# Linear attention: the intra-chunk value product as three float32r products, with the split on ScalarE and GpSimd

### What is the reference?

```python
H, DK, DV, CHUNK = 8, 128, 128, 128
q, k, v = x @ Wq, x @ Wk, x @ Wv              # per head, in chunks of 128 tokens
causal = jnp.tril(jnp.ones((CHUNK, CHUNK), dtype=bool))

def step(S, qkv):
    qb, kb, vb = qkv
    attn = jnp.einsum('bhid,bhjd->bhij', qb, kb)
    attn = jnp.where(causal, attn, 0.0)
    o = jnp.einsum('bhij,bhjv->bhiv', attn, vb) + jnp.einsum('bhid,bhdv->bhiv', qb, S)
    S = S + jnp.einsum('bhid,bhiv->bhdv', kb, vb)
    return (S, o)
o = rmsnorm(o, out_norm_w)
return o @ Wo
```

### What does the change do?

The one float32 product of the tokens with the masked scores becomes three float32r products (high by high, high by low, low by high). ScalarE copies the masked scores to `AT_hi` in every step, behind `causal` and ahead of its copy of `yT`; GpSimd subtracts to get `AT_lo`, ahead of the root of its step. Once a row the same is done with the 128x512 tokens (`high_htok` in ScalarE's step 3, `low_htok` in GpSimd's step 4). The product waits for both halves. VectorE gets one more wait and no work.

```diff
--- before.py
+++ after.py
@@ -1543,6 +1543,9 @@
                 C_hi = sb("C_hi", [P, 2, NT - 1, D], f32r, at=st)
                 C_lo = sb("C_lo", [P, 2, NT - 1, D], f32r, at=st)
                 AT_sb = sb("AT_sb", [P, 2, 4, P], at=st)
+                AT_hi, AT_lo = sb("AT_hi", [P, 2, 4, P], f32r, at=st), sb("AT_lo", [P, 2, 4, P], f32r, at=st)
+                htok_hi = sb("htok_hi", [P, 2, NT, D], f32r, at=st)
+                htok_lo = sb("htok_lo", [P, 2, NT, D], f32r, at=st)
                 yT_hi, yT_lo = sb("yT_hi", [P, 2, 4 * P], f32r, at=st), sb("yT_lo", [P, 2, 4 * P], f32r, at=st)
                 junk = sb("junk", [P, 2, 4, DB], at=st)
                 ss = sb("ss", [P, 2, 4], at=st)
@@ -1555,6 +1558,8 @@
                 G_done, G_hi_ready, G_ready = sem("b_G_done", st), sem("b_G_hi_ready", st), sem("b_G_ready", st)
                 C_done, C_hi_ready, C_ready = sem("b_C_done", st), sem("b_C_hi_ready", st), sem("b_C_ready", st)
                 att_done, att_ready = sem("b_att_done", st), sem("b_att_ready", st)
+                att_hi_ready, att_lo_ready = sem("b_att_hi_ready", st), sem("b_att_lo_ready", st)
+                htok_hi_ready, htok_lo_ready = sem("b_htok_hi_ready", st), sem("b_htok_lo_ready", st)
                 y_done, y_hi_ready, y_ready = sem("b_yT_done", st), sem("b_yT_hi_ready", st), sem("b_yT_ready", st)
                 o_done = sem("b_o_done", st)
                 squares = sem("b_squares", st)
@@ -1564,6 +1569,7 @@
 
                 TR_AT, NORM_AT, HTOK_AT, Y_AT, C_AT = 2, 0, 1, 3, 7
                 COMBINE_AT, STATS_AT, RSTD_AT = (4, 5), 6, 6
+                HTOK_SPLIT_AT = 3
 
                 combine = Combine("b", st, 2)
 
@@ -1608,14 +1614,20 @@
                             g, i = group_chunk(s)
                             ps = bankY[s % 2]
                             four = ps[:, :].rearrange("p (h i) -> p h i", i=P)
-                            pe.wait_ge(att_ready, START + b * NS + s + 1)
+                            pe.wait_ge(att_hi_ready, START + b * NS + s + 1)
+                            pe.wait_ge(att_lo_ready, START + b * NS + s + 1)
+                            if g == 0 and i == 0:
+                                pe.wait_ge(htok_lo_ready, START + b + 1)
                             if i > 0:
                                 if g == 0 and i == 1:
                                     pe.wait_ge(C_ready, START + b + 1)
                                 tile = slice(i * P, (i + 1) * P)
                                 matmul3(four, C_hi[:, u, i - 1, :], C_lo[:, u, i - 1, :],
                                         G_hi[:, 4 * g:4 * g + 4, tile], G_lo[:, 4 * g:4 * g + 4, tile], stop=False)
-                            nc.tensor.matmul(four, ahead.htok_sb[:, u, i, :], AT_sb[:, s % 2, :, :], start=(i == 0),
+                            nc.tensor.matmul(four, htok_hi[:, u, i, :], AT_hi[:, s % 2, :, :], start=(i == 0),
+                                             stop=False)
+                            nc.tensor.matmul(four, htok_hi[:, u, i, :], AT_lo[:, s % 2, :, :], start=False, stop=False)
+                            nc.tensor.matmul(four, htok_lo[:, u, i, :], AT_hi[:, s % 2, :, :], start=False,
                                              stop=True).then_inc(y_done, 1)
 
                         def outputs(b, s):
@@ -1674,7 +1686,7 @@
 
                     @block.scalar
                     def _(act):
-                        begin(act, hi_ready, G_hi_ready, C_hi_ready, y_hi_ready, squares)
+                        begin(act, hi_ready, G_hi_ready, C_hi_ready, y_hi_ready, att_hi_ready, htok_hi_ready, squares)
 
                         def high_G(b, s):
                             act.wait_ge(G_done, START + b * HB + s + 5)
@@ -1686,6 +1698,17 @@
                             nc.scalar.activation(C_hi[:, u, :, :],
                                                  bankJ[:, 0:(NT - 1) * D].rearrange("p (k d) -> p k d", d=D),
                                                  ACT.Copy).then_inc(C_hi_ready, 1)
+
+                        def high_att(b, s):
+                            act.wait_ge(att_ready, START + b * NS + s + 1)
+                            act.wait_ge(y_done, START + b * NS + s - 1)
+                            nc.scalar.activation(AT_hi[:, s % 2, :, :], AT_sb[:, s % 2, :, :],
+                                                 ACT.Copy).then_inc(att_hi_ready, 1)
+
+                        def high_htok(b, u):
+                            act.wait_ge(ahead.htok, START + b + 1)
+                            nc.scalar.activation(htok_hi[:, u, :, :], ahead.htok_sb[:, u, :, :],
+                                                 ACT.Copy).then_inc(htok_hi_ready, 1)
 
                         def high_y(b, s):
                             act.wait_ge(y_done, START + b * NS + s + 1)
@@ -1709,12 +1732,15 @@
                                     ahead.act_evacuate(act, b + 1, 1 - u, hi_ready)
                                 if s == C_AT and not last:
                                     high_C(b + 1, 1 - u)
+                                high_att(b, s)
                                 if s > 0:
                                     high_y(b, s - 1)
                                 elif not first:
                                     high_y(b - 1, NS - 1)
                                 if s < 4 or not last:
                                     high_G(b, s)
+                                if s == HTOK_SPLIT_AT and not last:
+                                    high_htok(b + 1, 1 - u)
                                 if s >= 2:
                                     square(b, s - 2)
                                 elif not first:
@@ -1723,6 +1749,7 @@
                         ahead.act_evacuate(act, 0, 0, hi_ready)
                         for h in range(4):
                             high_G(-1, 4 + h)
+                        high_htok(0, 0)
                         high_C(0, 0)
                         each_row(act, row)
                         high_y(B - 1, NS - 1)
@@ -1740,10 +1767,21 @@
 
                     @block.gpsimd
                     def _(pool):
-                        begin(pool, pool_root, root_ready, *ahead.of_pool)
+                        begin(pool, pool_root, root_ready, att_lo_ready, htok_lo_ready, *ahead.of_pool)
+                        def low_att(b, s):
+                            pool.wait_ge(att_hi_ready, START + b * NS + s + 1)
+                            nc.gpsimd.tensor_tensor(AT_lo[:, s % 2, :, :], AT_sb[:, s % 2, :, :], AT_hi[:, s % 2, :, :],
+                                                    ALU.subtract).then_inc(att_lo_ready, 1)
+
+                        def low_htok(b, u):
+                            pool.wait_ge(htok_hi_ready, START + b + 1)
+                            nc.gpsimd.tensor_tensor(htok_lo[:, u, :, :], ahead.htok_sb[:, u, :, :],
+                                                    htok_hi[:, u, :, :], ALU.subtract).then_inc(htok_lo_ready, 1)
+
                         nc.gpsimd.memset(dim_eps[:, :], DB * EPS).then_inc(dim_eps_ready, 1)
                         ahead.pool_rstd(pool, 0, 0)
                         ahead.pool_finish(pool, 0, 0)
+                        low_htok(0, 0)
                         ahead.pool_rstd(pool, 1, 1)
                         pool.wait_ge(dim_eps_ready, 1)
 
@@ -1759,6 +1797,7 @@
                         def row(b, u):
                             first, last = is_row(b, 0), is_row(b, B - 1)
                             for s in range(NS):
+                                low_att(b, s)
                                 if s >= 3:
                                     root(b, s - 3)
                                 elif not first:
@@ -1767,6 +1806,8 @@
                                     if not first:
                                         pool.wait_ge(y_done, START + b * NS)
                                     ahead.pool_finish(pool, b + 1, 1 - u)
+                                if s == HTOK_SPLIT_AT + 1 and not last:
+                                    low_htok(b + 1, 1 - u)
                                 if not last and not is_row(b, B - 2):
                                     if s == RSTD_AT:
                                         ahead.pool_rstd(pool, b + 2, u)
@@ -1798,6 +1839,7 @@
 
                         def causal(b, s):
                             dve.wait_ge(att_done, START + b * NS + s + 1)
+                            dve.wait_ge(att_lo_ready, START + b * NS + s - 1)
                             nc.vector.tensor_tensor(AT_sb[:, s % 2, :, :],
                                                     bankA[:, :].rearrange("p (h i) -> p h i", i=P),
                                                     keep[:, :].unsqueeze(1).to_broadcast([P, 4, P]),
```

### What does the profiler show before the change?

How to read it: one execution, slowest core, us unless ns; L and a number is a source line. 1 busy time by engine, 2 the same in 40 slices (tenths; PEclk the granted TensorE clock), 3 DMA queues, 4 the chain that set the end, 5 groups by cost and what they waited for, 6 DMA issues and landing times. The chain is left out here.

```text
span 1490.5 us, 29765 instructions
## 1 busy us (share of the span) xinstructions
PE 1287.9 (86%) x8079; PEld 952.2 (64%) x8079; DVE 911.0 (61%) x3717; ACT 779.1 (52%) x2347; POOL 528.7 (35%) x735
## 2 busy tenths in 40 slices
PE   7999999999999997799947999999948776099991
PEld 5666666676667665588734777777735444078871
DVE  5677777676777764344335888788746556234445
ACT  5877777777877773243313555555523333033340
POOL 2111324232423233444431333333223666534441
PEclk9999999999999998799977999999979999599996
DMA  9000000000000000322220000000000000122225
GB/s 300 8 1 2 9 9 11 8 12 7 12 7 12 9 8 18 74 63 64 65 71 15 15 15 15 16 0 1 1 1 2 28 29 29 59 55 64 62 65 183
DMA packets 54424, 53.01 MB, mean 36 GB/s; under 512 B 7309, under 2 KB 43066, under 8 KB 54298
## 3 DMA queue, kind: packets, MB, share of 16 engines
q1 hardware_dynamic: 39584, 30.98, 7.5%
q0 software_dynamic: 8896, 17.84, 3.6%
q10 hardware_dynamic: 5818, 2.73, 0.6%
HBM read 29.48 MB, written 22.05 MB: 35 GB/s over the span
## 5 line engine op out<-in xcount | busy, mean ns | idle before, releaser
L1271 ACT ACTIVATE prob<-prob,negmax 128x512 f32<-128x512 f32 (+3 forms) x512 | 282.9, 555 | 124.7 <-DVE negmax L1361 124.7
L1361 DVE CUSTOM_DVE_ANT_0 prob<-bank,mask 128x512 f32<-128x512 f32 (+3 forms) x512 | 227.1, 481 | 110.7 <-PE bank L1108 109.8
L1427 POOL TENSOR_TENSOR Vs<-Vh_sb,rinv 128x256 f32<-128x256 f32 x128 | 78.0, 609 | 397.5 <-DVE rinv L1338 397.5
L999 POOL DMA_INDIRECT expert_out<-f_x_yb,f_x_to x142 | 136.0, 958 | 192.7 <-DVE f_x_yb L985 159.1
L1124 PE MATMUL bank<-prob,Vs 128*64 128x512 f32 (+3 forms) x1024 | 167.4, 448 | 2.8 <-ACT zT L1260 2.8
L633 POOL DMA_INDIRECT expert_in<-f_xn,f_slot x128 | 127.4, 995 | 35.8 <-issue 31.7
L923 PE MATMUL bank<-f_x_xbT,W_sb 128*128 128x256 f32 x568 | 137.9, 387 | 1.3 <-DVE f_x_xbT L959 1.3
L1124 PEld LDWEIGHTS bank<-prob,Vs 128*64 128x64 f32 x1024 | 62.4, 136 | 95.0 <-issue 82.5
L945 ACT ACTIVATE f_x_hid<-bank,cols 128x256 f32<-128x256 f32 x144 | 60.2, 473 | 119.8 <-PE bank L923 117.2
L983 DVE CAST f_x_to<-f_x_this_to 128x1 int32<-128x1 f32 x142 | 21.8, 154 | 156.1 <-PE bank L931 92.4
L923 PEld LDWEIGHTS bank<-f_x_xbT,W_sb 128*128 128x128 f32 x568 | 104.7, 194 | 13.8 <-DVE f_x_xbT L959 2.1
(11 more groups left out here) (249 smaller groups left out, 3161.4 us busy)
## 6 DMA issues: line engine op xcount, KB each, us to landing
f_x_xb<-expert_in SPq DMA_DIRECT2D x73, 130.0 KB
b_crows<-expert_out SPq DMA_DIRECT2D x16, 256.0 KB, 2.8
c_crows<-expert_out SPq DMA_DIRECT2D x16, 256.0 KB, 4.0
expert_out<-f_x_yb,f_x_to POOLq DMA_INDIRECT x142
x_sb<-in_L_attn_a_x_dram SPq DMA_DIRECT2D x8, 256.0 KB, 7.3
W_sb<-in_L_ffn_W_dram SPq DMA_DIRECT2D x1, 2048.0 KB, 9.9
expert_in<-f_xn,f_slot POOLq DMA_INDIRECT x128
out_dram<-x_sb ACTq DMA_DIRECT2D x8, 256.0 KB, 3.8
```

What stands on the lines that cost most here:

```text
L999: pool.indirect_dma_start(yg, bass.IndirectOffsetOnAxis(ap=self.to[:, t:t + 1], axis=0), self.yb[:, t, :], None).then_inc(self.stored[t], 16)
L1271: nc.scalar.activation(mine, mine, ACT.Exp, scale=-1.0, bias=negmax[:, n % 4, t, a:a + 1], accum_out=rowsum[:, n % 4, t, a:a + 1]).then_in ...
L1361: nc.vector.tensor_tensor_reduce(out=prob[:, n % 4, a, columns_of(n, which)], in0=bankS[which][a][:, 0:width[i]], in1=mask[:, T - width[i] ...
L1427: nc.gpsimd.tensor_tensor(Vs[:, m % 4, :, :].rearrange("p t (a d) -> p t a d", a=2), V_sb[:, quarter % 2, small:big + 1:big - small, pair] ...
```

### What were the times without the change?

| what | value |
|---|---|
| time, median of 3 runs | 1490.92 us (1490.8 to 1496.55) |
| the profiled execution's own time; its span | 1492.22 us; 1490.5 us |
| busy over the span: PE, DVE, ACT, POOL | 86%, 61%, 52%, 35% |
| 1000 to 1040 us, inside the stage: PE, DVE, ACT, POOL busy | 39.18, 34.17, 22.68, 13.26 of 40 us, granted clock 1.00 |
| `yT_hi` and `G_hi`, ACT 128x512 into float32r | 598 and 599 ns each |
| `z_sb`, one head added, DVE | 345 ns each |
| `ms`, the step on POOL ahead of `ro` | 199 ns each |

### What did the forecast say?

TensorE was taken as the pace, with its saving lost in plain steps to a loop between masks. About 3 us, 2.4 us, 1 us and 1 us gave +7 us: 1497 us, range 1486 to 1509.

### Faster or slower?

Change in run time: +1.9%.

The changed kernel takes 1521.15 us (1518.09 to 1525.0) against 1491.91 us (1490.8 to 1496.55) for the kernel before in the same runs. The ratio is 1.0192, with a 95% interval of 1.0175 to 1.0209: slower by about 29 us, well above the predicted 1497 us. The profiled execution took 1519.19 us, with a span of 1517.4 us.

A forecast was written before the change was run, and what follows sets the result against it.

The forecast's parts named there:

- What bounds the stage: Linear attention: TensorE sets the pace, busy 39.18 of 40 us; VectorE's mask waits for it 0.50 to 0.54 us a step.
- TensorE's saving: Linear attention: three float32r products for one float32 save 0.16 us a step, 64 times, at most 10 us.
- The loop: Linear attention, mask to mask via copy, remainder, root, head: 4.4 us; adds about 3 us in last four steps, 2.4 us elsewhere.
- The step that failed: Linear attention steps with transposes, Gram products or extra VectorE work: the 0.16 us saving stays, or neither counts.
- Start and end: Linear attention: about 1 us at the start for splitting first tokens, 1 us at the end where last values wait.

### Why was the prediction wrong?

**Main cause of the outcome.** GpSimd's new 128x512 subtraction, once a step, runs while VectorE has four operations that read and write SBUF alone, and one of each four is held until the subtraction is over: the longest took 1385 ns instead of 352. That makes up to four groups a sequence (normalising the next tokens, the start of `z`, two additions of expert rows), 25 in all, about 1.0 us longer, each in a step that VectorE's work already bounded. With the subtraction left out and everything else kept, the kernel took 0.9985 of the time before; with the subtraction alone added to the kernel before, 1.0130; with all work kept and the four groups moved 1.5 us later in their steps, 1.0049 instead of 1.0192. From VectorE's first mask of the scores to its last, one mask a step and 64 in all, the changed kernel took 317.73 us and the kernel before 287.43 us. With GpSimd's root ahead of the subtraction in the changed kernel it was 310.98 us, and with the subtraction left out 285.11 us, 25.9 us less.

**What bounds the stage: half right.** The prediction took TensorE as the pace of nearly every step, from 39.18 busy us of 40 and from three masks of the last sequence that waited 0.50 to 0.54 us for it. The last sequence has none of VectorE's extra groups. In steps 0, 3, 4 and 5 of the others, where they have one, the way through VectorE set the step. Leaving the subtraction out showed it: those steps stayed at 4.4 and 4.87 us though TensorE had 0.16 us less to do. Busy shares of 98% for TensorE and 85% for VectorE looked like one bound; the modelled ends of overlapping matmuls fill up the first.

**TensorE's saving: right in size, smaller in worth.** Three float32r products of 512 columns took 0.69 us and the float32 one 0.85, as said. Of the 10 us at most, 2.3 us arrived between first and last mask in the run without the subtraction.

**The loop: right in kind, near in size.** The prediction saw that the mask, ScalarE's copy, GpSimd's remainder and root and the head that VectorE adds ahead of the next mask close a loop of 4.4 us; the masks of the last sequence came 4.27 us apart. Its cost was put at 3 us in the last four steps and 2.4 us elsewhere; with the root taken ahead of the subtraction 0.55% came back, 8 us, and 6.75 us by the trace. Without held groups beside it the loop costs more: with a power of a 128x6 tile as long as the subtraction in its place, the masks spread over 295.54 us, 10.4 us more than with nothing there.

**The step that failed.** The prediction had it that in steps with extra VectorE work the saving stays or nothing counts, and priced GpSimd's subtraction only as a link in a chain, at 1.29 us. It never asked whether VectorE's own instructions keep their length beside it. They don't, which is a term of 25 us that the forecast sum had at nothing: VectorE's SBUF-only operations went from 36.7 us to 61.7 us over the stage, and VectorE's busy time from 911.0 to 936.4 us over the span. The sum is then 25 from the held groups, 6.75 from the loop beside them and 2.3 back from TensorE, 29.5 us, against 30.3 us found between the masks.

**It could be read beforehand.** In the kernel before there is one place where GpSimd streams a 128x512 tile beside such a group, ahead of the first step. From its timeline:

```profile
776.92 2.06 DVE L351 TENSOR_SCALAR z_sb<-x_sb,b_mv,b_power 128x128 f32<-128x128 f32 x4
...
777.09 1.30 POOL L379 TENSOR_TENSOR b_htok<-b_xn,wn_sb 128x512 f32<-128x512 f32 x1 [1.23 <-DVE b_xn L364]
```

The group takes 2.06 us, where the same four take 1.11 us elsewhere, and the slowest of the 32 instructions of that line took 1294 ns against a median of 342. A maximum of nearly four times the median was the warning.

The Trainium skill, "SBUF — State Buffer", section "Who interferes with whom", states that VectorE and GpSimd share one pair of SBUF ports, that whoever starts first keeps it for its whole instruction, and that a VectorE instruction with two SBUF inputs contends with a GpSimd instruction that reads SBUF, while one with at most one SBUF input, outside its two-port modes, does not. The trace agrees for the additions of expert rows, which have two inputs in SBUF, in all 12 cases between the masks (1365 to 1385 ns), and the subtraction beside them took up to 1.46 us instead of 1.30. The operations on `z_sb` and `b_xn`, which have one tensor and two scalars per partition as inputs, were held as well (1325 ns beside 1.31 us); by the same section they would have to be in a two-port mode, which no run here shows. It agrees for the other side too, as this remainder, which has one input in SBUF and one in PSUM, keeps its 0.69 us in the middle of a subtraction of the changed kernel (39 of the 64 remainders of `yT` started during one, and none took over 694 ns):

```profile
996.17 1.30 POOL L1773 TENSOR_TENSOR AT_lo<-AT_sb,AT_hi 128x512 fp32r<-128x512 f32 x1 [2.85 <-ACT AT_hi L1705]
996.73 0.69 DVE L1824 TENSOR_TENSOR yT_lo<-bank,yT_hi 128x512 fp32r<-128x512 f32 x1 [0.28 <-ACT yT_hi L1715]
```

It does not agree for a power of 128x6 elements. That reads SBUF as well and lasts 1.33 us, and it held neither kind of VectorE operation, though it was itself lengthened beside them, to 1.48 us at most; there the measurement decides.

**Start and end: too much.** 1 us each was forecast; the trace shows less than 0.1 us at either end, as it is 22.9 us from VectorE's first `z_sb` operation of the stage to the first mask and 22.0 us from the last mask to the next stage, in both kernels.

### What carries over to other kernels?

Before work on a large tile goes to an idle GpSimd, list the VectorE instructions that will lie beside it in time and have all their tensors in SBUF. Each group of them lost 1.0 us here beside an operation of 1.3 us, and the profile books it as VectorE busy time: look for a maximum far above the median in the view of one source line. A saving on TensorE is worth something only in the steps where TensorE is last; take the distance from step to step, kind by kind, not the busy share.

### What did the runs show of the hardware that had not been expected?

- One GpSimd subtraction a step, whose result nothing reads, made the kernel 1.3% slower by lengthening VectorE's SBUF-only operations: 344 ns as a rule, up to 1211 ns beside it. Operations with an input in PSUM kept their length beside a subtraction.
- A GpSimd power on 128x6 elements, 1.32 us long as a rule, did not lengthen them at all (at most 347 ns for the additions between 880 and 1080 us), while they lengthened it, to 1.48 us at most. So the length of the GpSimd operation alone is not what holds VectorE; whether it is the size of the tile or the kind of operation was not separated.
- Of four such VectorE operations only one is lengthened each time, by about what is left of GpSimd's operation, and the next ones run at full speed.
- In one step of the changed kernel TensorE waited 0.84 us up to 963.24 us and 1.65 us up to 965.86 us for VectorE. Its granted clock was 0.66 between 965 and 970 us, part of it at the lower of its two levels (1.2 and 2.4 GHz), and 1.00 in the 5 us before and behind. From first to last mask it was 0.98 against 1.00 in the kernel before, and also 0.98 with a power of a 128x6 tile in the subtraction's place, where most of the loss is gone; so it is a small part of the loss at most.
